# A transformer's attention with undivided probabilities: where the norms and the inverse row sums are applied

## The chip, the cores and the metric

The kernel runs on the 8 cores of one Trainium2 chip. The time is that of the slowest core, in microseconds of the device. Each of the 4 batches goes to two cores, which repeat its work up to the last product and each work out half of its columns. A core has five engines that run side by side and meet at semaphores: TensorE (PE in the rows), VectorE (DVE), ScalarE (ACT), GpSimd (POOL) and SyncE (SP), whose queue starts the transfers of the weights.

## The reference

A cross attention and a causal attention come first (not touched by the change), then six layers of a local transformer on 128 rows of 512 values per batch. What matters of one layer, with 16 heads of 64 and one window of 128 rows:

```python
qkv = shift_tokens(x) @ Wqkv
q = l2norm(q) * qs;  k = l2norm(k) * ksc          # per row and head
q = q * cos * scale + rotate_half(q) * sin * scale
k = k * cos / scale + rotate_half(k) * sin / scale
sim = jnp.einsum('bhwie,bhwje->bhwij', bq, bk2) * 8.0      # causal mask
attn = jax.nn.softmax(sim, -1)
x = (attn @ v) @ Wo + x
xs = shift_tokens(x)
xn = layernorm(xs) * g + b
a, gate = jnp.split(xn @ W1 + b1, 2, -1)
x = (a * gelu(gate)) @ W2 + b2 + x
```

## The kernel before

**Stages.** A layer takes about 80 us. Its attention works on two halves of the heads, `a` = 0 and 1, of 8 heads each, and within a half on groups `g` of 4 heads. PE makes the products k0, q0, k1, q1 (index `r` = 0 to 3), v0 and v1, each 128 x 512. Weights of Wqkv and W1 are split into a high part (ACT, line 1188) and a low part (DVE, line 1193, one instruction for a quarter of a chunk of weights), and such a product is three matmuls for each quarter (lines 1718, 1719, 1726). Then comes the out product with Wo (line 1705, "wo"), a shift of the rows by one (line 1841), the layer norm, three gate and three value products, and three products with W2.

**Norms.** For each `r`, ACT copies the product (`rows`, line 1324) and squares it, DVE sums the squares (`sums`, 1502) and scales the sums (`halve`, 1508), ACT makes a first inverse norm (`norms`, 1331 and 1335), and DVE refines it in three small steps (`newton1` to `newton3`, 1523, 1527, 1531). Beside that DVE multiplies by the cosines (`straight`, 1492), POOL by the sines (`sines`, 1437), and DVE adds both (`rotate`, 1517 and 1518). The keys are multiplied by their inverse norm on POOL (`keys`, 1447), the queries on DVE (`scale`, 1211). Only then does PE turn queries and keys of a half (`turn`, 1798). DVE copies the turned queries to `qT` (`queries`, 1484), ACT the turned keys to `kD` (ACT's `keys`, 1344 and 1345), and PE makes the scores (1807 is the mask, 1813 the products).

**Softmax.** For a group, DVE takes the row maxima (`max`, 1537) and negates them (`negate`, 1542), ACT makes the exponentials with their row sums, one instruction for a head (`exp`, 1355), DVE inverts the sums (`invert`, 1547) and divides the probabilities (`divide`, 1552, 128 x 512). PE turns the divided probabilities (`turn_probs`, 1821), ACT copies the first group (`probs`) and DVE the second (1557), PE multiplies by v (`values`, 1834), and the mixed values are copied to `mixT` (`mix`: ACT, at line 1308, for three groups, DVE, 1564, for the last). `out` 0 and `out` 1 are the two halves of the Wo product.

**Order.** The order on each engine is written out by hand in `ATTENTION_PE`, `ATTENTION_ACT`, `ATTENTION_DVE` and `ATTENTION_POOL`; every engine takes its list strictly in order. The splits of the weights stand in these lists as `("split", place)`, and `SPLIT_HI` and `SPLIT_LO` say which chunks and quarters go to which place. Chunks 0 to 5 of a layer are Wqkv, 6 and 7 Wo, 8 to 13 the gate and value products, 14 to 16 W2, and 17 on belong to the next layer. Weights lie in a ring of 12 chunks; SP starts the load of a chunk when the chunk that had its slot has been used.

**Warm-up matmuls.** Behind `out` 1 PE runs 12 matmuls whose result nobody reads (`keep_clock`, line 1687), while DVE and ACT make the layer norm (lines 1573 to 1602), and then turns the normed rows (1866).

## Time and profile before

| | |
|---|---|
| median of 3 runs | 673.33 us (667.3 to 677.09) |
| profiled execution, slowest core | 671.82 us, span 669.7 us |
| spans of the 8 cores | 655.3 to 669.7 us |
| mean granted TensorE clock | 0.957 (slowest core) to 0.971 |
| busy share of PE, DVE, ACT, POOL | 88%, 69%, 55%, 12% |
| HBM read | 113.89 MB, 170 GB/s over the span |
| six layers of the transformer | 188 us to the end, about 80 us each |

A busy share is an average over stages. In the attention the engines hand small pieces of work to each other, so there the times at which each step starts say more than the shares do. The clock is a mean; in a short stretch it is read from the row of that stretch.

### The profile page before, as it was taken

Reading aid. Unit: us, or ns where it says so; the run is one execution under the profiler, and the core shown is the slowest. Engines: PE = TensorE matmul, PEld = TensorE weight load, DVE = VectorE, ACT = ScalarE, POOL = GpSimd, SP = SyncE. Lnnn points to the kernel's source line nnn. Section 1 sums busy time; section 2 is a strip of 40 time slices with the busy share of each in tenths; the row PEclk is TensorE's granted clock in tenths of the full one; section 3 lists DMA queues with packets and bytes.
Section 4 is the critical chain, followed back from the end, with each engine's and each line's share of the span. In section 5 each row is a group of like instructions: output and inputs, shape, how many; then the busy total and the mean of one; then the engine's idle time right before and its main releaser. Section 6 shows DMA issues by size and latency. Waiting matters only on the chain.

```text
span 669.7 us, 9541 instructions; the slowest of 8 cores (655.3 to 669.7 us)
## 1 busy us (share of the span) xinstructions
PE 586.3 (88%) x3389; PEld 451.7 (67%) x3389; DVE 464.7 (69%) x930; ACT 368.8 (55%) x818; POOL 82.3 (12%) x79
## 2 busy tenths in 40 slices
PE   8999888998888789788898789977899878997878
PEld 4787655766666559666596558865588655876657
DVE  3756775865649775587858976679666887758760
ACT  3423685874447646466465836467364674556611
POOL 0100000005443000230004100031000400022000
PEclk8999898999989899978999989989899898998899
DMA  7416999957839347993499946896379944996000
GB/s 212 120 33 134 220 227 237 272 190 249 242 72 301 134 131 174 307 297 117 153 238 314 283 131 200 209 294 212 126 210 279 304 131 136 211 327 208 1 0 8
DMA packets 71835, 128.00 MB, mean 191 GB/s; under 512 B 7527, under 2 KB 20905, under 8 KB 70350
## 3 DMA queue, kind: packets, MB, share of 16 engines
q1 hardware_dynamic: 71790, 127.41, 67.0%
q8 instruction: 27, 0.44, 0.3%
q14 instruction: 18, 0.15, 0.1%
HBM read 113.89 MB, written 0.13 MB: 170 GB/s over the span
## 4 chain that ended last, share of the span: by engine, by line
PE 35%; DVE 21%; DMA 11%; issue 4%; ACT 1%; DVEq 0%; ACTq 0%
PE proj L1718 6%; PE proj L1719 6%; PE proj L1726 6%; DMA ring_raw<-in_L_ffn_W_dram 5%; PE proj L1705 3%; PE score L1705 3%; DVE ring_raw_as L1193 3%; DMA more<-in_L_ffn_W_dram 3%; DMA late<-in_L_ffn_W_dram 3%; DVE prob L1552 2%; DVE rowmax L1537 2%; DVE qkv_rows L1211 2%; DVE late_lo L1193 2%; PE proj L1687 2%; PE score L1813 2%
## 5 line engine op out<-in xcount | busy, mean ns | idle before, releaser
L1718 PE MATMUL proj<-ring_hi,xt 128*128 128x512 f32 (+1 forms) x288 | 115.2, 401 | 1.4 <-ACT xt L1308 0.5
L1193 DVE TENSOR_TENSOR ring_raw_as<-ring_raw,ring_hi 128x512 fp32r<-128x512 f32 (+1 forms) x152 | 88.9, 647 | 0.0
L1726 PE MATMUL proj<-ring_hi,xt 128*128 128x512 f32 (+1 forms) x288 | 76.1, 383 | 0.0
L1437 POOL TENSOR_TENSOR turned_half<-straight,cur_tab 128x512 f32<-128x512 f32 x24 | 37.4, 1569 | 312.4 <-ACT straight L1324 312.4
L1188 ACT CAST ring_hi<-ring_raw 128x1024 fp32r<-128x1024 f32 (+1 forms) x76 | 72.2, 991 | 6.0 <-DMA ring_raw<-in_L_ffn_W_dram 5.9
L1719 PE MATMUL proj<-ring_raw_as,xt 128*128 128x512 f32 (+1 forms) x176 | 68.2, 388 | 0.0
L1718 PEld LDWEIGHTS proj<-ring_hi,xt 128*128 128x128 f32 x288 | 56.0, 194 | 16.5 <-issue 4.0
L1726 PEld LDWEIGHTS proj<-ring_hi,xt 128*128 128x128 f32 x288 | 53.3, 191 | 9.3
L614 DVE TENSOR_REDUCE chunkmax<-score_a 128x1 f32<-128x512 f32 x64 | 43.4, 687 | 16.8 <-PE score_a L788 16.7
L1193 DVE TENSOR_TENSOR late_lo<-late,ring_hi 128x512 fp32r<-128x512 f32 (+1 forms) x88 | 53.0, 660 | 0.0
L494 ACT ACTIVATE prob_a<-score_a,rowmax_a 128x512 f32<-128x512 f32 x64 | 43.7, 692 | 12.2 <-DVE rowmax_a L618 12.2
L1188 ACT CAST ring_hi<-late 128x1024 fp32r<-128x1024 f32 (+1 forms) x44 | 43.1, 1013 | 2.0 <-DMA late<-in_L_ffn_W_dram 1.9
L1620 DVE TENSOR_TENSOR prob<-proj,straight 128x512 f32<-128x512 f32 (+1 forms) x18 | 11.4, 633 | 45.4 <-ACT straight L1387 17.1
L822 PE MATMUL turn_a<-ident,prob_a 128*128 128x128 f32 x256 | 41.7, 287 | 0.8 <-DVE probT_a L637 0.4
L1719 PEld LDWEIGHTS proj<-ring_raw_as,xt 128*128 128x128 f32 x176 | 34.2, 194 | 5.7
L1394 ACT COPY hidT<-turnb 128x512 f32<-128x512 f32 (+1 forms) x18 | 9.3, 516 | 51.1 <-PE turnb L1885 51.1
L822 PEld LDWEIGHTS turn_a<-ident,prob_a 128*128 128x128 f32 x256 | 30.3, 145 | 10.5 <-issue 6.9
L1355 ACT ACTIVATE prob<-score,negmax 128x128 f32<-128x128 f32 x96 | 34.2, 376 | 4.3 <-DVE negmax L1542 3.8
L301 POOL TENSOR_TENSOR ring_raw_as<-ring_raw,ring_hi 128x1024 fp32r<-128x1024 f32 x7 | 18.2, 2608 | 140.2 <-ACT ring_hi L471 140.2
L1719 PE MATMUL proj<-late_lo,xt 128*128 128x512 f32 (+1 forms) x88 | 34.4, 391 | 0.0
L1798 PE MATMUL turnb<-ident,qkv_rows 128*128 128x128 f32 x96 | 15.3, 312 | 19.4 <-DVE qkv_rows L1211 19.4
L1308 ACT CAST xt<-turnb 128x256 fp32r<-128x256 f32 x24 | 8.6, 373 | 39.3 <-PE turnb L1866 14.6
(251 smaller groups left out, 1266.0 us busy)
## 6 DMA issues: line engine op xcount, KB each, us to landing
ring_raw<-in_L_ffn_Wqkv_dram SPq DMA_DIRECT2D x24, 1024.0 KB, 7.6
ring_raw<-in_L_ffn_W_dram SPq DMA_DIRECT2D x18, 1024.0 KB, 17.6
late<-in_L_ffn_W_dram SPq DMA_DIRECT2D x12, 1024.0 KB, 15.8
late<-in_L_ffn_Wqkv_dram SPq DMA_DIRECT2D x10, 1024.0 KB, 7.7
ring_raw<-in_L_ffn_Wo_dram SPq DMA_DIRECT2D x6, 1024.0 KB, 12.1
ring_raw<-in_L_ffn_W_dram SPq DMA_DIRECT2D x8, 684.0 KB, 15.0
late<-in_L_ffn_Wo_dram SPq DMA_DIRECT2D x5, 1024.0 KB, 16.8
ring_raw_as<-ring_hi SPq DMA_DIRECT2D x16, 256.0 KB, 8.3
```

Source lines behind the costliest of these rows:

```text
L301: ops.tensor_tensor(slot_lo[c][:, cols], slot_raw[c][:, cols], slot_hi[c][:, cols].bitcast(F32), ALU.subtract).then_inc(done, 1)
L494: nc.scalar.activation(prob[:, h % 2, 512 * c:512 * c + 512], score_bank(h, c), ACT.Exp, bias=rowmax[:, h % 2:h % 2 + 1], accum_out=sums[: ...
L614: nc.vector.tensor_reduce(chunkmax[:, h % 2, c:c + 1], score_bank(h, c), AX.X, ALU.max).then_inc(chunkmax_ready, 1)
L822: ins = nc.tensor.transpose(turnb[:, c % 2, t * P:(t + 1) * P], prob[:, h % 2, at:at + P], ident[:])
L1188: nc.scalar.copy(hi[high_slot(g)][:, ts, 0:n], raw[g % RING][:, ts, 0:n]).then_inc(hi_ready.sem, 1)
L1193: nc.vector.tensor_tensor(piece(lo, g, t), piece(raw, g, t), piece(hi, g, t).bitcast(F32), ALU.subtract).then_inc(lo_ready.sem, 1)
L1355: ins = nc.scalar.activation(prob[:, a, h], score[:, h], ACT.Exp, bias=negmax[:, a, h:h + 1], accum_out=psums[:, a, h:h + 1])
L1437: nc.gpsimd.tensor_tensor(turned_half[:, r % 2].rearrange("p (h d) -> p h d", h=HALF), straight[:, r % 2].rearrange("p (h d) -> p h d", h= ...
L1705: ins = nc.tensor.matmul(dst, rows(t)[r], raw[g % RING][r, t, cols], start=first and t == 0, stop=last and t == count - 1)
L1718: nc.tensor.matmul(dst, high(t)[r], hi[high_slot(g)][r, t, cols], start=first and t == 0, stop=False)
L1719: nc.tensor.matmul(dst, high(t)[r], lo[g % RING][r, t, cols], start=False, stop=False)
L1726: ins = nc.tensor.matmul(dst, low(t)[r], hi[high_slot(g)][r, t, cols], start=False, stop=last and t == count - 1)
```

## The change

Four things change in each of the six layers.

1. The queries are no longer multiplied by their inverse norm. Instead the inverse norm of the query row multiplies the score inside the exponential, as ACT's `scale` operand, and the negated maximum is multiplied by it too. The keys are scaled on DVE, not on POOL.
2. The probabilities are not divided. PE turns them as they are. The inverse row sums are spread by PE over 64 rows of a bank per head (`turn_sums`: the sums as stationary operand, the identity as moving operand), ACT copies that bank to `turned_half` (`sums`), and DVE multiplies the mixed values by it as it takes them out of their bank (`divided_mix`, 128 x 512, one for a half of the heads, where four copies of 128 x 256 were).
3. The 24 low quarters of a layer that DVE splits behind the scores stand at other places: 2, 3, 2, 3, 8 and 6 at max0, max1, div1, p1, wo and ln before; 2, none, 1, 7, 3 and 11 now.
4. The 12 warm-up matmuls become 4, 3 and 2, with a wait for the layer norm's variance and one for its inverse root between them.

```diff
-WARM = 12
+WARM_LN = (4, 3, 2)
...
-SPLIT_LO = {"x": [(5, 0), (5, 1), (5, 2), (5, 3)], "max0": [(8, 0), (8, 1)], "max1": [(8, 2), (8, 3), (9, 0)],
-    "div1": [(9, 1), (9, 2)], "p1": [(9, 3), (10, 0), (10, 1)], "wo": [(10, 2), (10, 3), (11, 0), (11, 1), (11, 2), (11, 3),
-    (12, 0), (12, 1)], "ln": [(12, 2), (12, 3), (13, 0), (13, 1), (13, 2), (13, 3)], "g0": [(17, 0), (17, 1)],
+SPLIT_LO = {"x": [(5, 0), (5, 1), (5, 2), (5, 3)], "max0": [(8, 0), (8, 1)], "div1": [(8, 2)],
+    "p1": [(8, 3), (9, 0), (9, 1), (9, 2), (9, 3), (10, 0), (10, 1)], "wo": [(10, 2), (10, 3), (11, 0)],
+    "ln": [(11, 1), (11, 2), (11, 3), (12, 0), (12, 1), (12, 2), (12, 3), (13, 0), (13, 1), (13, 2), (13, 3)],
+    "g0": [(17, 0), (17, 1)],
...
-    ("values", 0, 0), ("values", 0, 1), ("turn_probs", 1, 0), ("turn_probs", 1, 1), ("out", 0), ("values", 1, 0),
-    ("values", 1, 1), ("out", 1))
+    ("turn_sums", 0), ("values", 0), ("turn_probs", 1, 0), ("turn_probs", 1, 1), ("out", 0), ("turn_sums", 1),
+    ("values", 1), ("out", 1))
...
-    ("keys", 1), ("exp", 0, 1), ("probs", 0), ("exp", 1, 0), ("values", 1),
-    ("exp", 1, 1), ("split", "v1"), ("mix", 0, 0), ("mix", 0, 1), ("probs", 1), ("split", "p1"), ("mix", 1, 0), ("split", "wo"))
+    ("values", 1), ("keys", 1), ("exp", 0, 1), ("probs", 0), ("exp", 1, 0),
+    ("sums", 0), ("exp", 1, 1), ("split", "v1"), ("probs", 1), ("sums", 1), ("split", "p1"), ("split", "wo"))
...
-    ("newton2", 1), ("newton3", 1), ("scale", 0), ("sums", 2), ("halve", 2), ("queries", 0), ("straight", 2),
+    ("newton2", 1), ("keys", 0), ("newton3", 1), ("sums", 2), ("halve", 2), ("queries", 0), ("straight", 2),
     ("sums", 3), ("newton1", 2), ("rotate", 2), ("newton2", 2), ("halve", 3), ("straight", 3),
-    ("max", 0, 0), ("newton1", 3), ("newton3", 2), ("newton2", 3), ("negate", 0, 0), ("newton3", 3), ("rotate", 3),
-    ("scale", 1), ("max", 0, 1), ("negate", 0, 1), ("invert", 0, 0), ("divide", 0, 0), ("queries", 1), ("split", "max0"),
-    ("max", 1, 0), ("negate", 1, 0), ("invert", 0, 1), ("divide", 0, 1),
-    ("max", 1, 1), ("negate", 1, 1), ("probs", 0), ("split", "max1"), ("invert", 1, 0), ("divide", 1, 0),
-    ("invert", 1, 1), ("divide", 1, 1), ("split", "div1"), ("probs", 1), ("split", "p1"), ("mix", 1, 1), ("split", "wo"))
-ATTENTION_POOL = (("sines", 0), ("sines", 1), ("keys", 0), ("sines", 2), ("sines", 3), ("keys", 1))
+    ("max", 0, 0), ("newton1", 3), ("newton3", 2), ("newton2", 3), ("negate", 0, 0), ("keys", 1), ("newton3", 3), ("rotate", 3),
+    ("max", 0, 1), ("negate", 0, 1), ("queries", 1), ("split", "max0"),
+    ("max", 1, 0), ("negate", 1, 0), ("invert", 0), ("max", 1, 1), ("negate", 1, 1), ("probs", 0), ("mix", 0),
+    ("invert", 1), ("split", "div1"), ("probs", 1), ("split", "p1"), ("mix", 1), ("split", "wo"))
+ATTENTION_POOL = (("sines", 0), ("sines", 1), ("sines", 2), ("sines", 3))
...
                     ins = nc.scalar.activation(prob[:, a, h], score[:, h], ACT.Exp, bias=negmax[:, a, h:h + 1],
+                                               scale=rnorm[:, 2 * a + 1, h:h + 1],
                                                accum_out=psums[:, a, h:h + 1])
...
+            def turned_sums(a):
+
+                turned_high(l, f"r{a}", turned_half[:, a], bank(f"r{a}")[:], turn_read_act)
...
+            def scaled_keys(a):
+
+                r = 2 * a
+                dve.wait_ge(rotated.sem, rotated.at(l, r + 1))
+                dve.wait_ge(newton_done.sem, newton_done.at(l, r + 1))
+                rows = krow[:, a].rearrange("p (h d) -> p h d", h=HALF)
+                nc.vector.tensor_tensor(rows, rows, rnorm[:, r].unsqueeze(2).to_broadcast([P, HALF, DH]),
+                                        ALU.mult).then_inc(k_scaled.sem, 1)
...
+                dve.wait_ge(newton_done.sem, newton_done.at(l, 2 * a + 2))
+                nc.vector.scalar_tensor_tensor(out=negmax[:, a, hs], in0=rowmax[:, hs], scalar=-1.0, in1=rnorm[:, 2 * a + 1, hs],
+                                               op0=ALU.mult, op1=ALU.mult).then_inc(negmax_ready.sem, 1)
+
+            def reciprocals(a):
+                dve.wait_ge(probs_ready.sem, probs_ready.at(l, 2 * a + 2))
+                nc.vector.reciprocal(rsums[:, a], psums[:, a]).then_inc(recip_ready.sem, 1)
...
+            def divided_mix(a):
+
+                dve.wait_ge(turned.sem, turned.at(l, turn_no[f"m{a}"] + 1))
+                dve.wait_ge(turn_read_act.sem, turn_read_act.at(l, TURN_ACT.index(f"r{a}") + 1))
+                nc.vector.tensor_tensor(mixT[:, 4 * a:4 * a + 4], bank(f"m{a}").rearrange("p (h t) -> p h t", h=4),
+                                        turned_half[:, a].rearrange("p (h t) -> p h t", h=4), ALU.mult).then_inc(turn_read_dve.sem, 1)
...
-                pe.wait_ge(q_scaled[a].sem, q_scaled[a].at(l, 1))
+                pe.wait_ge(rotated.sem, rotated.at(l, 2 * a + 2))
...
-                pe.wait_ge(probs_normed.sem, probs_normed.at(l, 2 * a + g + 1))
+                pe.wait_ge(probs_ready.sem, probs_ready.at(l, 2 * a + g + 1))
...
+            def turn_sums(a):
+
+                dst = turn_bank(l, f"r{a}")
+                pe.wait_ge(recip_ready.sem, recip_ready.at(l, a + 1))
+                for h in range(HALF):
+                    r = DH * (h % 2)
+                    k = h // 2
+                    ins = nc.tensor.matmul(dst[r:r + DH, k * P:(k + 1) * P], rsums[:, a, h:h + 1].to_broadcast([P, DH]), ident[:],
+                                           start=True, stop=True)
+                ins.then_inc(turned.sem, 1)
...
+            def values(a):
                 pe.wait_ge(v_ready.sem, v_ready.at(l, a + 1))
-                dst = turn_bank(l, f"m{a}{'ab'[g]}")
-                if g == 0:
-                    pe.wait_ge(turn_read_act.sem, turn_read_act.at(l, TURN_ACT.index(f"p{a}a") + 1))
-                else:
-                    pe.wait_ge(turn_read_dve.sem, turn_read_dve.at(l, TURN_DVE.index(f"p{a}b") + 1))
...
+                    pe.wait_ge(turn_read_dve.sem, turn_read_dve.at(l, TURN_DVE.index(f"m{a}") + 1))
...
-            keep_clock(out_of("h0"), WARM)
+            keep_clock(out_of("h0"), WARM_LN[0])
+            pe.wait_ge(stats_ready.sem, stats_ready.at(l, 2))
+            keep_clock(out_of("h0"), WARM_LN[1])
+            pe.wait_ge(rstd_ready.sem, rstd_ready.at(l, 1))
+            keep_clock(out_of("h0"), WARM_LN[2])
...
```

DVE, from the end of `rotate` 1 to the copy of the turned queries, before:

```order
L1518 TENSOR_TENSOR qkv_rows<-qkv_rows,turned_half 128x8x32
L1523 TENSOR_TENSOR step_tmp<-rnorm 128x8
L1531 SCALAR_TENSOR_TENSOR rnorm<-step_tmp,rnorm 128x8
L1527 TENSOR_TENSOR step_tmp<-step_tmp,ss 128x8
L1531 SCALAR_TENSOR_TENSOR rnorm<-step_tmp,rnorm 128x8
L1211 TENSOR_TENSOR qkv_rows<-qkv_rows,rnorm 128x512
L1502 TENSOR_REDUCE ss<-prob 128x8
L1508 TENSOR_SCALAR ss<-ss 128x8
L1484 COPY qT<-turnb 128x512
```

and now (line 1486 is the scaling of the keys):

```order
L1507 TENSOR_TENSOR qkv_rows<-qkv_rows,turned_half 128x8x32
L1512 TENSOR_TENSOR step_tmp<-rnorm 128x8
L1520 SCALAR_TENSOR_TENSOR rnorm<-step_tmp,rnorm 128x8
L1516 TENSOR_TENSOR step_tmp<-step_tmp,ss 128x8
L1486 TENSOR_TENSOR qkv_rows<-qkv_rows,rnorm 128x512
L1520 SCALAR_TENSOR_TENSOR rnorm<-step_tmp,rnorm 128x8
L1491 TENSOR_REDUCE ss<-prob 128x8
L1497 TENSOR_SCALAR ss<-ss 128x8
L1467 COPY qT<-turnb 128x512
```

The first 128x512 product was that of the queries and is that of the keys; it stands ahead of the last `newton3`, not behind it.

DVE, from the last divisions to the first addition to X, before:

```order
L1547 RECIPROCAL rsums<-psums 128x4
L1552 TENSOR_TENSOR prob<-prob,rsums 128x512
L1547 RECIPROCAL rsums<-psums 128x4
L1552 TENSOR_TENSOR prob<-prob,rsums 128x512
L1193 TENSOR_TENSOR late_lo<-late,ring_hi 128x512 x2
L1557 COPY probT<-proj 128x512
L1193 TENSOR_TENSOR late_lo<-late,ring_hi 128x512 x3
L1564 COPY mixT<-turnb 128x256
L1193 TENSOR_TENSOR late_lo<-late,ring_hi 128x512 x6
L1193 TENSOR_TENSOR late_lo<-late,ring_hi 128x342 x2
L1573 TENSOR_TENSOR X<-score,X 128x256
```

and now, from the last maxima on (1541 is the copy of turned probabilities, 1547 the division of the mixed values):

```order
L1526 TENSOR_REDUCE rowmax<-score 128x4
L1532 SCALAR_TENSOR_TENSOR negmax<-rowmax,rnorm 128x4
L1541 COPY probT<-turnb 128x512
L1547 TENSOR_TENSOR mixT<-turnb,turned_half 128x512
L1537 RECIPROCAL rsums<-psums 128x8
L1192 TENSOR_TENSOR ring_raw_as<-ring_raw,ring_hi 128x512
L1541 COPY probT<-proj 128x512
L1192 TENSOR_TENSOR ring_raw_as<-ring_raw,ring_hi 128x512
L1192 TENSOR_TENSOR late_lo<-late,ring_hi 128x512 x6
L1547 TENSOR_TENSOR mixT<-turnb,turned_half 128x512
L1192 TENSOR_TENSOR late_lo<-late,ring_hi 128x512 x3
L1557 TENSOR_TENSOR X<-score,X 128x256
```

Eight splits stood between the last `mixT` and the addition to X; three do now. The two divisions of `prob` and the separate `mixT` copy are gone.

PE, from the second group of turned probabilities of the first half to those of the second half, before:

```order
L1821 MATMUL turnb<-ident,prob 128x128 [waits probs_normed,turn_read_dve]
L1821 MATMUL turnb<-ident,prob 128x128 x3
L1834 MATMUL turnb<-probT,qkv_rows 64x128 [waits turn_read_act,v_ready]
L1834 MATMUL turnb<-probT,qkv_rows 64x128 x3
L1834 MATMUL turnb<-probT,qkv_rows 64x128 [waits turn_read_dve,turn_read_act,v_ready]
L1834 MATMUL turnb<-probT,qkv_rows 64x128 x3
L1821 MATMUL proj<-ident,prob 128x128 [waits probs_normed,v_ready]
L1821 MATMUL proj<-ident,prob 128x128 x3
L1821 MATMUL proj<-ident,prob 128x128 [waits probs_normed,v_ready]
```

and now:

```order
L1805 MATMUL turnb<-ident,prob 128x128 [waits probs_ready,turn_read_dve]
L1805 MATMUL turnb<-ident,prob 128x128 x3
L1815 MATMUL turnb<-ident,rsums 64x128 [waits recip_ready,turn_read_act]
L1815 MATMUL turnb<-ident,rsums 64x128 x7
L1828 MATMUL turnb<-probT,qkv_rows 64x128 [waits turn_read_act,v_ready]
L1828 MATMUL turnb<-probT,qkv_rows 64x128 x3
L1828 MATMUL turnb<-probT,qkv_rows 64x128 [waits turn_read_dve]
L1828 MATMUL turnb<-probT,qkv_rows 64x128 x3
L1805 MATMUL proj<-ident,prob 128x128 [waits probs_ready,v_ready]
L1805 MATMUL proj<-ident,prob 128x128 x3
L1805 MATMUL proj<-ident,prob 128x128 [waits probs_ready,v_ready]
```

The turned probabilities wait for the exponentials alone, and 8 small matmuls on the sums stand ahead of the values.

## Rows read from the trace of the kernel before

**Rows 1.** Timeline of PE, layer 2: start us, us, engine, line, what [idle before, releaser].

```profile
366.71 1.09 PE L1798 MATMUL turnb<-ident,qkv_rows 128*128 128x128 f32 x8 [1.81 <-DVE qkv_rows L1211]
...
370.41 0.39 PE L1807 MATMUL score<-mask,ident 128*128 128x512 bf16 x1
...
375.32 1.04 PE L1798 MATMUL turnb<-ident,qkv_rows 128*128 128x128 f32 x8
...
384.81 0.63 PE L1821 MATMUL proj<-ident,prob 128*128 128x128 f32 x4 [1.96 <-DVE prob L1552]
...
386.09 1.89 PE L1705 MATMUL score<-ring_raw,mixT 128*128 128x256 f32 x8
...
389.64 1.09 PE L1834 MATMUL turnb<-probT,qkv_rows 128*64 128x128 f32 x16
390.86 1.97 PE L1705 MATMUL score<-ring_raw,mixT 128*128 128x256 f32 x8
...
396.05 0.70 PE L1841 MATMUL score<-X,shiftm 128*128 128x256 f32 x2 [1.93 <-DVE X L1573]
...
397.02 4.44 PE L1687 MATMUL proj<-mask,ident 128*128 128x512 bf16 x12
401.30 0.60 PE L1866 MATMUL turnb<-ident,turned_half 128*128 128x128 f32 x4
```

**Rows 2.** Timeline of DVE, layer 2.

```profile
363.86 1.05 DVE L1531 SCALAR_TENSOR_TENSOR rnorm<-step_tmp,rnorm 128x8 f32<-128x8 f32 x1
365.01 1.64 DVE L1211 TENSOR_TENSOR qkv_rows<-qkv_rows,rnorm 128x512 f32<-128x512 f32 x1
...
367.28 0.53 DVE L1508 TENSOR_SCALAR ss<-ss 128x8 f32<-128x8 f32 x1
...
391.12 4.54 DVE L1193 TENSOR_TENSOR late_lo<-late,ring_hi 128x512 fp32r<-128x512 f32 x8
...
399.79 0.88 DVE L1602 SCALAR_TENSOR_TENSOR turned_half<-turned_half,rstd,bB 128x256 f32<-128x256 f32 x2
...
408.30 0.69 DVE L1620 TENSOR_TENSOR prob<-proj,straight 128x512 f32<-128x512 f32 x1 [1.68 <-issue]
```

**Rows 3.** Timeline of POOL, layer 2.

```profile
364.84 2.95 POOL L1437 TENSOR_TENSOR turned_half<-straight,cur_tab 128x512 f32<-128x512 f32 x2
```

**Rows 4.** Timeline of ACT, layer 2.

```profile
368.88 0.58 ACT L1345 COPY kD<-turnb 64x512 f32<-64x512 f32 x1
...
377.59 0.37 ACT L1355 ACTIVATE prob<-score,negmax 128x128 f32<-128x128 f32 x1
...
381.63 0.40 ACT L1355 ACTIVATE prob<-score,negmax 128x128 f32<-128x128 f32 x1
```

**Rows 5.** Timeline of PE, the same steps in layers 1, 3 and 5.

```profile
287.37 1.97 PE L1798 MATMUL turnb<-ident,qkv_rows 128*128 128x128 f32 x8 [6.06 <-DVE qkv_rows L1211]
...
292.98 0.39 PE L1807 MATMUL score<-mask,ident 128*128 128x512 bf16 x1
...
445.46 1.97 PE L1798 MATMUL turnb<-ident,qkv_rows 128*128 128x128 f32 x8 [4.02 <-DVE qkv_rows L1211]
...
605.37 1.92 PE L1798 MATMUL turnb<-ident,qkv_rows 128*128 128x128 f32 x8 [3.40 <-DVE qkv_rows L1211]
...
610.69 0.39 PE L1807 MATMUL score<-mask,ident 128*128 128x512 bf16 x1
```

**Rows 6.** Timeline of PE, first out product of layer 1.

```profile
308.78 3.45 PE L1705 MATMUL score<-more,mixT 128*128 128x256 f32 x8
```

**Rows 7.** Windows: us; busy PE, PEld, DVE, ACT, POOL (x instructions); PEclk, DMA share, GB/s.

```profile
308.00:312.00 4.00, 3.81 (x13) 3.21 (x13) 3.65 (x7) 2.48 (x3) 0.00 (x0) 0.57 0.03 7
```

**Rows 8.** Groups of ACT's instructions: busy us, mean ns | idle before.

```profile
L1335 ACT ACTIVATE rnorm<-lnbuf,half_log 128x8 f32<-128x8 f32 x24 | 7.2, 301 | 0.8
...
L1331 ACT ACTIVATE lnbuf<-ss 128x8 f32<-128x8 f32 x24 | 5.0, 207 | 15.5 <-DVE ss L1508 15.5
```

**Rows 9.** Waits of ACT in the six layers: us in total, times, longest.

```profile
ACT ring_hi L1188 <- DMA ring_raw<-in_L_ffn_W_dram: 5.9, 3, 4.6
```

70 lines of the change are left out of this document (16 added, 54 removed).

## The prediction

> **What bounds the kernel now.** The change touches only the attention and the layer norm of the six layers, so I read the timelines of one layer first, then the same steps in the others. In layer 2, PE waits at four places inside them [rows 1]: 1.81 us before it turns the queries and keys of the first half, for the scaling of the queries on DVE; then, between the turn of the second half (375.32) and the first out product (386.09), several times for the divided probabilities, the longest 1.96; 1.93 before the shift, for the addition to X; and at 397.02 it runs the 12 warm-up matmuls until 401.30. ACT and DVE hand each other short steps meanwhile. So the path through this part is the chain exponentials, DVE, PE, and not the throughput of one engine. In the feed-forward part PE runs without a gap, and nothing of its work changes.
>
> Two things multiply the waits. The scaling of the queries takes 1.64 us where a product of the same shape takes 0.69 [rows 2]: POOL's two multiplications by the sines, 2.95 us together, run at that time [rows 3], and the last small step of the norms before it takes 1.05 for the same reason. And after long waits PE works at 1.2 GHz: in layers 1, 3 and 5 the turn of 8 squares takes 1.92 to 1.97 us against 1.09, and from the turn to the scores it takes 5.61 and 5.32 us in layers 1 and 5 against 3.70 in layer 2 [rows 1, 5]; the first 8 out products of layer 1 take 3.45 against 1.89 [rows 1, 6], at a mean granted clock of 0.57 [rows 7].
>
> **The change, part by part.** Times are relative to the rows of layer 2, then carried to the others.
>
> *Norms.* PE no longer waits for scaled queries but for scaled keys, which DVE makes ahead of the last small step: from about 363.85, where the 1.05 us step stands now [rows 2], for the 0.61 us by which such a product moves the next instruction, to 364.5. PE's product ends at 364.9 (366.71 less 1.81), so its wait of 1.81 goes. It does not all come back. POOL's sines start when the keys' product lets them and hold up DVE's last small step and `halve` (0.53 us for 8 numbers a row now, 367.28 [rows 2]) as they do today, and behind `halve` ACT makes the norm and the turned keys, which end at 369.46 now [rows 4]. I put these 0.5 us earlier, at 368.95, so that the scores start at 369.0, not 370.41: 1.4 us. Layer 0 is like layer 2. In layers 1, 3, 4 and 5 a late split of weights on ACT shifts the whole chain, the wait is 6.06, 4.02, 2.46 and 3.40 us (three of them in [rows 5]), and the chain gives 2.2 us at the turn in each. In layers 3 to 5 less than 2 us of wait are left, as in layer 2 now, after which PE is still at 2.4 GHz; so the 1.4 to 1.6 us of slow work go too, but the turned keys then bound the scores at 4.3 us behind the turn: 3.1, 3.2 and 3.3 us. Layer 1 keeps 3.9 us of wait and, I take it, the slow clock: 2.2. **Sum 14.6 us.**
>
> *From the second turn to the first out product*, 10.77 us now [rows 1]. The copies of the keys end and the exponentials start 2.27 us behind the turn (377.59), a group takes 1.4, and the last group starts at 381.63 [rows 4]. New on this chain: each exponential has a second operand per row. A short ACT instruction without one takes 207 ns, with one 301 [rows 8], so I take 0.09 us for each of the 96, 0.37 a group, with nothing as the other end. Then turn and out product: exponentials to 4.0 us behind the turn, second scores 5.2, turned probabilities 5.65, `turn_sums`. That last is 8 matmuls of the shape of the values, 16 of whose records take 1.05 us from start to end of issue (1.09 [rows 1]): to 6.7. ACT copies them to 7.3, then makes the last group (1.4 and 0.37) to 9.1; PE turns it at once, 0.45 and a hand-over of 0.1, since DVE's divisions and the three splits between them are gone: 9.65. Gain 1.1 a layer, **6.6 us in all**. The division of the mixed values, 0.69 us as a product from PSUM of that shape takes at 408.30 [rows 2], lies beside ACT's last group.
>
> *The clock in the first out product.* Layers 0, 1, 3 and 5 run it slowly, 1.1 to 1.6 us over the 1.89 of layer 2; layer 1 is the row shown. With no wait above 1.4 us ahead of it I take it as fast: **5.3 us**.
>
> *From the out product to the shift*, 9.96 us now. New on the path: `turn_sums` 1, 1.05 us; and the second half's product waits for one division of 0.69 and two hand-overs of 0.05 behind all values, where the first group's copy is hidden now: it starts 1.7 us later. But eight splits (4.54 us [rows 2]) stand ahead of the addition to X; with three it is done 2.4 us behind the start of the second product, before PE reaches the shift at 3.0 (of 5.19 now, 390.86 to 396.05). Gain 5.19 less 3.03 less 1.7: 0.5, **3 us in all**. The seven splits now ahead of that division end about 0.3 us before it is wanted.
>
> *Warm-up.* In layers 2, 3 and 4 the 12 matmuls run slowly and end 1.0 us behind the first normed half, which is ready at 400.25 (399.79 and half of 0.88 [rows 2]), while PE turns at 401.30. The last two of the new order end earlier: 0.9 each, **2.6 us**.
>
> *Costed at nothing.* Five more splits follow the layer norm, 2.7 us of DVE. They stand ahead of the first product with the gelu, at 408.30, where DVE idles 1.68 us [rows 2]; that is then 1.0 us late, and PE turns its result only behind the next product, 2 us on. If that cover were gone, 1 us a layer. POOL's keys go from POOL, where nothing waits for them ahead of DVE's own step. No transfer is added; SP's loads follow PE's products.
>
> **Sum:** 14.6 + 6.6 + 5.3 + 3 + 2.6 = 32 us from 671.8 us, the profiled execution: 639.8. The median shown is 1.5 higher, so **641 us**.
>
> **A rule against one term.** The keys' product on DVE escapes POOL only because it starts some 0.3 us before ACT's copy lets POOL begin. Were POOL first, it would take 1.64 instead of 0.69 [rows 2], 0.95 a layer, 5.7 us: 647. Rows 2 and 3 show the held instruction, not the rule behind it. The Trainium skill, SBUF — State Buffer, section "Who interferes with whom", says that VectorE with two SBUF inputs and GpSimd share a port pair that the first to issue keeps for its whole instruction. By that rule the order of those 0.3 us decides, and the outcome is 641 or 647 with nothing between.
>
> **Rivals.**
> - *The clock takes back what the waits give* (21%). The sum spends about 12 us on work that returns to 2.4 GHz (5.3, 2.6, and 4.6 in layers 3 to 5). For it: in layers 2 to 4 the clock fell after one wait of 1.93 us. The new order leaves several pauses of about 1 us, and in the layer norm 9 warm-up matmuls with pauses where 12 ran on end. Losing 12 us gives 653; with 1 us more at the start of each feed-forward part, 659.
> - *The weights become the bound* (6%). ACT waited 4.6 us for a transfer in layer 1, 5.9 in three waits on that buffer [rows 9]. But the transfers idle in the later attention, 0.03 of their time at 308 to 312 us [rows 7], and the late chunk is loaded off PE's feed-forward products, which do not move. If the early half of the gain were lost, 14.6 us, the time is 656.
> - *Slower than before* (3%): TensorE stays at 1.2 GHz. A stretch of x us of work at 2.4 GHz takes 2x; in one layer some 17 of the 26 us from the second turn (375.32) to the turned normed rows (401.30) are PE work, and the first feed-forward products follow. The gain of 5.3 a layer is used up once 5.3 us more of such work are slow; with 9 us, the kernel is at 671.8 - 32 + 54 = 694, or 695 beside the median. The slow stretches seen now end after some 4 us, which speaks against it.
> - *POOL first* (10%): 647, worked out above.
>
> **How the numbers follow.** The forecast has 60%, its own range 632 to 650: the second operand at nothing gives 4.4 us more (two groups a layer on the chain), and the terms of 2.6 to 5.3 us may each fail. The range of 8 in 10 reaches into the first rival: 630 to 659. A change of 2%, 13.5 us, is about what a measurement of this kernel can tell. Faster than 659.9 is all of the forecast, POOL first, most of the first two rivals: 0.87; within 2% 0.10; slower 0.03.
>
> **What would show it.** PE waits below 2 us at the first turn in all layers but 1; the 128x512 product on the keys at 0.69, not 1.64; exponentials at 0.46 instead of 0.37; turn to out product 9.7 us, out product to shift 9.5; a mean granted clock above 0.957. Wrong it would be if the clock falls below that, if the wait before `mixT` is over 1.7 us, or if PE waits for hidden rows in the feed-forward part.

## The result and the profile after

The changed kernel takes 639.37 us (median of four runs, 637.94 to 696.18), the kernel before 675.21 us (four runs, 667.3 to 717.76). The ratio is 0.9531, 95% interval 0.9416 to 0.9646. In part of the runs of every kernel some cores show a lower granted clock (here about 0.94 or less, where 0.98 is usual) and end some 10 us later or more: ratios leave out most such runs, and *spans* and steps below are means over the cores at the usual clock alone (0.97 and more; 0.95 and more in the kernels made from the one before and in the one without warm-up). The profiled execution took 638.09 us. From its page, and the clock of the slowest core:

```profile
span 636.3 us, 9865 instructions; the slowest of 8 cores (626.2 to 636.3 us)
...
PE 573.4 (90%) x3563; PEld 450.3 (71%) x3563; DVE 444.6 (70%) x900; ACT 378.2 (59%) x812; POOL 65.5 (10%) x67
...
PE 51%; DMA 6%; ACT 5%; DVE 5%; issue 2%; DVEq 0%; ACTq 0%
...
L1346 ACT ACTIVATE prob<-score,negmax,rnorm 128x128 f32<-128x128 f32 x96 | 42.9, 465 | 0.7 <-DVE negmax L1532 0.5
```

```profile
core 2: 636.3 us, clock 0.984
```

Of the chain of work that ended last DVE had 21% before and has 5% now; the clock of the eight cores was 0.957 to 0.971 and is 0.981 to 0.989. PE has 174 more instructions and is busy 13 us less, since fewer of them run at 1.2 GHz.

Layer 2 on PE, beside [rows 1]. Columns: start, duration (us), engine, line, operation, tiles, count, and in brackets the idle time before.

```profile
354.81 1.06 PE L1782 MATMUL turnb<-ident,qkv_rows 128*128 128x128 f32 x8 [0.40 <-issue]
...
358.47 0.39 PE L1791 MATMUL score<-mask,ident 128*128 128x512 bf16 x1
358.91 1.10 PE L1797 MATMUL score<-kD,qT 128*128 128x256 f32 x4
...
363.70 1.04 PE L1782 MATMUL turnb<-ident,qkv_rows 128*128 128x128 f32 x8
...
369.51 1.09 PE L1815 MATMUL turnb<-ident,rsums 128*64 128x128 f32 x16
...
373.15 0.63 PE L1805 MATMUL proj<-ident,prob 128*128 128x128 f32 x4 [1.09 <-ACT prob L1346]
373.62 1.89 PE L1689 MATMUL score<-ring_raw,mixT 128*128 128x256 f32 x8
...
380.02 1.97 PE L1689 MATMUL score<-ring_raw,mixT 128*128 128x256 f32 x8 [0.89 <-DVE mixT L1547]
...
383.12 0.59 PE L1835 MATMUL score<-X,shiftm 128*128 128x256 f32 x2
```

The waits of 1.81, 1.96 and 1.93 us are now 0.40, 1.09 and none; a wait of 0.89 ahead of the second half's out product is new, for the division of the mix. The row of the first turn names no releaser for its 0.40, but the keys' product on DVE ends 0.1 us ahead of it. DVE and ACT in the same layer, beside [rows 2] and [rows 4]:

```profile
354.02 0.69 DVE L1486 TENSOR_TENSOR qkv_rows<-qkv_rows,rnorm 128x512 f32<-128x512 f32 x1
354.62 1.24 DVE L1520 SCALAR_TENSOR_TENSOR rnorm<-step_tmp,rnorm 128x8 f32<-128x8 f32 x1
```

```profile
358.18 0.58 ACT L1336 COPY kD<-turnb 64x512 f32<-64x512 f32 x1
...
370.66 0.58 ACT L1299 COPY turned_half<-turnb 128x512 f32<-128x512 f32 x1 [0.57 <-PE turnb L1815]
371.14 0.46 ACT L1346 ACTIVATE prob<-score,negmax,rnorm 128x128 f32<-128x128 f32 x1
...
372.45 0.47 ACT L1346 ACTIVATE prob<-score,negmax,rnorm 128x128 f32<-128x128 f32 x1
```

The keys' product takes 0.69 us, in all 12 places; the small step behind it, for which PE no longer waits, is now the one that POOL holds up (1.24).

To compare the kernels I took six points in each layer from PE's timeline, and averaged the steps between them over the six layers and the cores. A step is from the first instruction of one point to that of the next: start of the layer (the first turn of X), first turn of queries and keys, second turn, first out product, shift, first turn of the normed rows, next layer; the last step of the last layer goes to the end of the execution. "Six layers" is six times their sum. All but the column *span* (all runs) is from one execution of each kernel.

| us in a layer | cores | start to turn 0 | to turn 1 | to out product | to shift | to normed rows | to next | six layers | span |
|---|---|---|---|---|---|---|---|---|---|
| before | 8 | 15.63 | 9.34 | 10.92 | 10.77 | 4.86 | 27.51 | 474.1 | 657.2 to 658.9 on three chips |
| changed | 8 | 13.38 | 8.95 | 9.92 | 9.50 | 4.47 | 27.88 | 444.5 | 630.3 |
| norms back | 8 | 15.49 | 9.27 | 9.20 | 9.50 | 4.44 | 27.73 | 453.7 | 641.2 |
| splits back | 5 | 13.53 | 8.98 | 9.92 | 11.10 | 4.55 | 27.86 | 455.7 | 642.3 |
| before, splits alone | 4 | 15.51 | 9.25 | 10.92 | 9.09 | 4.47 | 27.82 | 462.3 | 650.3 |
| keys on POOL | 4 | 13.76 | 8.85 | 9.92 | 9.50 | 4.44 | 27.88 | 446.1 | 632.3 |
| constant scale | 6 | 13.31 | 8.95 | 9.19 | 9.50 | 4.47 | 27.82 | 439.4 | 626.0 |
| 12 warm-up in a block | 8 | 13.31 | 8.92 | 9.92 | 9.50 | 4.47 | 27.81 | 443.5 | 631.7 |
| no warm-up | 6 | 13.30 | 8.93 | 9.92 | 9.50 | 4.47 | 29.39 | 453.0 | 639.7 |
| before, busy PE | 8 | 15.23 | 9.11 | 10.77 | 9.96 | 4.85 | 27.70 | 465.8 | 652.9 |

From the second turn to the normed rows, kernels that share the code agree within 0.1 us a step. The first step is less exact: where a transfer of weights is late, ACT's split and with it the norms are late, by up to some 4 us in a layer, and differently on each core. On undisturbed layers it is 14.56 us before and 12.68 after, with 8.60 and 8.82 us to the second turn.

### The profile page after: what moved, and what is told of

It reads as the page before. It is cut to its first block, busy times and chain, and to the rows that moved or that the text cites. A ratio compares the mean times of both kernels' runs of the same rounds, so it can differ in the third digit from the quotient of the medians.

```text
span 636.3 us, 9865 instructions; the slowest of 8 cores (626.2 to 636.3 us)
## 1 busy us (share of the span) xinstructions
PE 573.4 (90%) x3563; PEld 450.3 (71%) x3563; DVE 444.6 (70%) x900; ACT 378.2 (59%) x812; POOL 65.5 (10%) x67
## 4 chain that ended last, share of the span: by engine, by line
PE 51%; DMA 6%; ACT 5%; DVE 5%; issue 2%; DVEq 0%; ACTq 0%
PE proj L1702 9%; PE proj L1703 9%; PE proj L1710 9%; PE proj L1689 6%; PE score L1689 6%; ACT prob L1346 3%; DMA ring_raw<-in_L_ffn_W_dram 3%; DMA more<-in_L_ffn_W_dram 3%; PE score L1797 3%; PE turnb L1815 2%; PE turnb L1782 2%; PE proj L1718 1%; PE turnb L1880 1%; PE turnb L1828 1%; PE score L1791 1%
## 5 line engine op out<-in xcount | busy, mean ns | idle before, releaser
L1702 PE MATMUL proj<-ring_hi,xt 128*128 128x512 f32 (+1 forms) x288 | 113.8, 396 | 1.1 <-ACT xt L1299 0.5
L1710 PE MATMUL proj<-ring_hi,xt 128*128 128x512 f32 (+1 forms) x288 | 75.3, 380 | 0.0
L1428 POOL TENSOR_TENSOR turned_half<-straight,cur_tab 128x512 f32<-128x512 f32 x24 | 35.4, 1482 | 311.5 <-ACT straight L1315 311.5
L1703 PE MATMUL proj<-ring_raw_as,xt 128*128 128x512 f32 (+1 forms) x176 | 66.4, 378 | 0.0
L1702 PEld LDWEIGHTS proj<-ring_hi,xt 128*128 128x128 f32 x288 | 55.2, 192 | 15.8 <-issue 3.5
L1710 PEld LDWEIGHTS proj<-ring_hi,xt 128*128 128x128 f32 x288 | 52.6, 188 | 9.2
L1346 ACT ACTIVATE prob<-score,negmax,rnorm 128x128 f32<-128x128 f32 x96 | 42.9, 465 | 0.7 <-DVE negmax L1532 0.5
L1604 DVE TENSOR_TENSOR prob<-proj,straight 128x512 f32<-128x512 f32 (+1 forms) x18 | 11.4, 631 | 30.6 <-ACT straight L1378 14.3
L1797 PE MATMUL score<-kD,qT 128*128 128x256 f32 x96 | 25.5, 388 | 4.4 <-ACT kD L1336 4.2
```

The lines of the kernel that those rows point to most:

```text
L1346: ins = nc.scalar.activation(prob[:, a, h], score[:, h], ACT.Exp, bias=negmax[:, a, h:h + 1], scale=rnorm[:, 2 * a + 1, h:h + 1], accum_ou ...
L1428: nc.gpsimd.tensor_tensor(turned_half[:, r % 2].rearrange("p (h d) -> p h d", h=HALF), straight[:, r % 2].rearrange("p (h d) -> p h d", h= ...
L1702: nc.tensor.matmul(dst, high(t)[r], hi[high_slot(g)][r, t, cols], start=first and t == 0, stop=False)
L1703: nc.tensor.matmul(dst, high(t)[r], lo[g % RING][r, t, cols], start=False, stop=False)
L1710: ins = nc.tensor.matmul(dst, low(t)[r], hi[high_slot(g)][r, t, cols], start=False, stop=last and t == count - 1)
L1797: ins = nc.tensor.matmul(score[:, 2 * h:2 * h + 2].rearrange("p h t -> p (h t)"), qT[:, h], kD[:, h].rearrange("p e t -> p (e t)"), start= ...
```

## The experiments

Each kernel ran beside the kernel before on one chip, and its ratio is to that.

**The norms put back.** Diff against the changed kernel, in the orders (the scaling of the queries and POOL's multiplication are as before, the exponential has no `scale`):

```diff
-("newton2", 1), ("keys", 0), ("newton3", 1), ("sums", 2)
+("newton2", 1), ("newton3", 1), ("scale", 0), ("sums", 2)
-ATTENTION_POOL = (("sines", 0), ("sines", 1), ("sines", 2), ("sines", 3))
+ATTENTION_POOL = (("sines", 0), ("sines", 1), ("keys", 0), ("sines", 2), ("sines", 3), ("keys", 1))
```

> The changed kernel with the norms and the order of before: POOL scales the keys behind its second sines, DVE scales the queries, the exponential has no scale operand; undivided probabilities, spread sums, splits and warm-up stay as changed. Theory (each edit moves its own piece of the chain): the wait ahead of the first turn comes back with 1.7 to 2.2 us a layer and the exponentials are at 0.37 again instead of 0.46, which gives 0.7 us a layer back between the second turn and the first out product; 7 to 14 us above the changed kernel, 645 to 652. Rival (the gain sits in the attention half and the clock, the norms only matter where weights are late): within 3 us of the changed kernel, 637 to 641. Rival (the clock): long waits at the first turn bring slow turns and slow scores too, above 655.

661.11 us (647.65 to 663.3), ratio to before 0.9754 (0.9601 to 0.9907); the changed kernel stands at 0.9531. By steps: 2.4 us a layer more up to the second turn, 0.72 less behind it, where the exponentials have one operand less: 9.2 us in six layers, and spans 10.9 longer, both in the range expected. The theory of separate pieces holds, the rival of a gain only where weights are late falls: on undisturbed layers too the first turn comes 1.9 us later. Slow work comes back with the waits: from the first turn to the scores it takes more than 4.8 us in 17 of the 48 layers (six on each of eight cores), in 19 before and in 4 in the changed kernel.

**The splits put back.** Diff against the changed kernel:

```diff
-"wo": [(10, 2), (10, 3), (11, 0)],
-"ln": [(11, 1), (11, 2), (11, 3), (12, 0), (12, 1), (12, 2), (12, 3), (13, 0), (13, 1), (13, 2), (13, 3)],
+"wo": [(10, 2), (10, 3), (11, 0), (11, 1), (11, 2), (11, 3), (12, 0), (12, 1)],
+"ln": [(12, 2), (12, 3), (13, 0), (13, 1), (13, 2), (13, 3)],
```

> The changed kernel with eight splits of weights, not three, between the division of the second half's mix and the addition to X, and six behind the layer norm. Theory: eight splits at 0.61 us from the end of the second division (1 us behind the start of the second out product) end 2.0 us later than PE wants the shift; 3.09 us from out product 1 to the shift become 5.1, 12 us in six layers, and where the wait lets the clock fall the warm-up costs up to 0.9 more in a layer: 650 to 655. Rival (the splits are cover that anyone can hide, the gain of this stretch is the clock): 638 to 642.

655.8 us, 0.9685 (0.9596 to 0.9774). One layer of it (core 5), and PE's waits for X over six layers of the slowest core (in us, times, longest):

```profile
385.11 0.70 PE L1835 MATMUL score<-X,shiftm 128*128 128x256 f32 x2 [1.44 <-DVE X L1557]
```

```profile
PE score L1835 <- DVE X L1557: 8.6, 6, 1.4
```

1.6 us a layer to the shift, not 2.0; 11 us in six layers, 9.6 of them there, and spans 12 longer. Eight splits ahead of X do set the shift.

**The splits alone.** The same two lists, moved in the kernel before.

> The kernel before with one edit of the change: three splits ahead of the addition to X and eleven behind the layer norm. Theory: PE's wait before the shift, 11.6 us in six layers, goes, and the warm-up matmuls of layers 2 to 4 run fast: 12 to 14 us under the kernel before, 661 us at 675. Rival (the shift is then held by the out product and DVE's later work, or the feed-forward part waits for the five splits that now stand behind the layer norm): under 5 us gained, 670 or more.

668.11 us against 677.1, 0.9875 (0.9717 to 1.0034), which by itself does not settle it. The steps do: 10.77 to 9.09 from out product to shift, 4.86 to 4.47 behind it, 2.1 us a layer, 12 in all; the other steps together are the same within 0.1 us, and spans are 8.6 shorter. Inside the stretch to the shift, the way from the first out product to the second went from 5.58 to 5.99 us and the rest from 5.19 to 3.10, so part of the 2.1 us came back as slow work.

**Keys on POOL.** The changed kernel, with `scaled_keys` run by POOL between its second and third `sines`, as before; the queries stay unscaled.

> The changed kernel with only the scaling of the keys moved from DVE back to POOL, between its second and third sines. The queries stay unscaled. Theory (what counts is that no query is scaled in the chain; the keys' engine matters little): POOL's product takes 1.04 us against 0.69 and ends 0.3 us later than DVE's, its later sines start 0.5 us later: 0.3 us at the first turn and up to 0.5 at the scores, 2 to 5 us in all, 640 to 643. Rival (DVE is held by POOL for the whole product and the sines behind it, as the queries' product of before was for 1.64 us): 1 us or more a layer at the turn, 6 us or more, 645 and above.

653.55 us, 0.9733 (0.9594 to 0.9872): a time above what was expected. Spans tell more here: they are 2.0 longer and the six layers 1.6, about the low end of what was expected: in undisturbed layers turn 0 comes 0.18 us later (12.86, not 12.68) and the way to the second turn is 0.25 shorter (8.57, not 8.82). POOL and DVE in layer 2 (core 2):

```profile
348.71 1.04 POOL L1438 TENSOR_TENSOR qkv_rows<-qkv_rows,rnorm 128x512 f32<-128x512 f32 x1 [1.74 <-DVE rnorm L1528]
349.71 2.53 POOL L1428 TENSOR_TENSOR turned_half<-straight,cur_tab 128x512 f32<-128x512 f32 x2
```

```profile
348.52 0.17 DVE L1524 TENSOR_TENSOR step_tmp<-step_tmp,ss 128x8 f32<-128x8 f32 x1
348.72 1.05 DVE L1528 SCALAR_TENSOR_TENSOR rnorm<-step_tmp,rnorm 128x8 f32<-128x8 f32 x1
```

A step over 8 numbers takes 1.05 us because it starts 0.01 us behind POOL's product, and ends with it. But PE waits for the keys, which POOL has at 349.75, and not for that step. So what the norms gain comes from the queries that nobody scales, not from the engine that scales the keys.

**A constant scale.** The changed kernel with one line of the exponential replaced:

```diff
-scale=rnorm[:, 2 * a + 1, h:h + 1],
+scale=0.125,
```

> The changed kernel with a constant as scale of the exponentials instead of the inverse norms of the queries (so the norm of the queries is left out of the probabilities, in part). Theory: an exponential takes 0.37 us instead of 0.46 and two groups of four stand in the chain from the second turn to the first out product: 9.20 instead of 9.92 us, 4.3 us in all, 634. Rival (ACT's groups are covered by PE): 9.9 stays, 638.

644.96 us, 0.9628 (0.9515 to 0.974), a time that shows no gain. Steps and spans do: 9.19 instead of 9.92 to the out product, 0.73 us a layer, 4.4 us on the chain, and spans 4.3 shorter. The second operand costs what was expected, twice four exponentials of 0.09 us in a layer.

**Warm-up: 12 in a block, and none.** `WARM_LN = (12, 0, 0)` and `WARM_LN = (0, 0, 0)`.

> The changed kernel with the 12 warm-up matmuls in one block as before. Theory (in the kernel before they came late only because they ran slowly behind the wait for X, and that wait is gone): they end 2.7 us behind the shift, the normed rows are still turned 4.27 us behind it, within 1 us of the changed kernel in all, but PE then waits about 1.5 us in one piece. Rival (my term of 0.9 us a layer belongs to the new blocks): the step from shift to normed rows is 5.2 us again, 5 us in all, 643.

> The changed kernel without any of the nine warm-up matmuls in the layer norm. Theory (they keep the clock): PE stands still for the 4 us from the shift to the normed rows, the clock falls, the turn of the normed rows and the first feed-forward products run at 1.2 GHz: 1 to 2 us more in a layer, 6 to 12 us above the changed kernel, 645 to 651, with a mean clock below 0.97. Rival (the warm-up is only filling): the normed rows are turned at the same 4.27 us behind the shift and the feed-forward part stays at 27.4 us in a layer: 637 to 641.

In a block: 649.63 us (638.6 to 664.15), 0.9527 (0.939 to 0.9664); no step differs by more than 0.07 us, and spans by 1.4. Without: 660.45 us against 678.98; the lowest was 657.88. The normed rows come at the same time, and the feed-forward part takes 29.39 us instead of 27.88; spans are 9.4 longer. Its PE at the start of the feed-forward part of layer 2 (core 2), and two windows (us; busy time of PE, PEld, DVE, ACT, POOL; granted clock, DMA share, GB/s), the second pair the changed kernel's:

```profile
389.06 1.09 PE L1861 MATMUL turnb<-ident,turned_half 128*128 128x128 f32 x4 [3.24 <-DVE turned_half L1586]
```

```profile
388.00:392.00 4.00, 2.94 (x9) 2.40 (x10) 3.07 (x9) 2.19 (x4) 0.00 (x0) 0.50 0.59 224
392.00:396.00 4.00, 4.00 (x13) 3.10 (x13) 4.00 (x10) 2.31 (x4) 0.00 (x0) 0.65 0.00 0
```

```profile
388.00:392.00 4.00, 4.00 (x19) 3.15 (x18) 3.77 (x8) 3.95 (x6) 0.00 (x0) 1.00 0.13 50
392.00:396.00 4.00, 4.00 (x19) 3.28 (x18) 4.00 (x10) 2.29 (x3) 0.00 (x0) 1.00 0.66 231
```

After 3.24 us of standing still the clock is 0.50, 1.2 GHz, and stays there for some 6 us of work on this core, less on others: the cost is up to 2.6 us in a layer, 1.5 in the mean. The warm-up is worth 9 us in six layers, its division into blocks nothing that these runs show.

**A busy PE in the kernel before.** PE does the values of the first half's second group four times:

```diff
-for h in range(4 * g, 4 * g + 4):
+for h in [*range(4 * g, 4 * g + 4)] * (4 if (a, g) == (0, 1) else 1):
```

> The kernel before with PE doing the second half of the first values four times (the same result written again), which fills 1.4 of the 1.96 us in which it waits for the divided probabilities ahead of the first out product; nothing else is changed. Theory (the slow clock in the first out product comes from that wait): the first out product is fast in nearly all layers, 4.8 us from it to out product 1 where the mean is 5.6 now, and the second turn to the first out product stays at 10.8 to 10.9: 4 to 5 us under the kernel before. Rival (the clock there does not depend on this wait): 5.6 stays, no gain.

Layer 1 of it (core 4), beside [rows 6]:

```profile
301.84 1.97 PE L1834 MATMUL turnb<-probT,qkv_rows 128*64 128x128 f32 x32 [0.29 <-DVE probT L1557]
304.45 0.63 PE L1821 MATMUL proj<-ident,prob 128*128 128x128 f32 x4 [0.65 <-DVE prob L1552]
...
305.73 1.89 PE L1705 MATMUL score<-more,mixT 128*128 128x256 f32 x8
```

Of the wait of 1.96 us 0.65 is left, 1.3 is filled with repeated work, and the out product takes 1.89 where layer 1 of the profiled core took 3.45. From out product to out product all 48 layers take less than 5 us, where 20 of 48 did before; the mean falls from 5.58 to 4.77, and 0.15 more is gained ahead of it: 5.8 us in six layers for nothing but keeping PE busy. Spans are 4.3 shorter (652.9, 657.2 before on this chip), while the medians, 677.65 us against 670.35 with runs of 663.79 to 684.74, do not show it. The slow clock is caused by that wait, which is shown.

**What no run separates.** The three splits at `max1` stand ahead of the last two divisions in the kernel before, and the change takes away both; no run takes away only one. DVE and ACT in layer 2 of the kernel before (core 0), ahead of PE's wait of 1.96 us and its row at 384.81 [rows 1]:

```profile
381.96 1.28 DVE L1193 TENSOR_TENSOR ring_raw_as<-ring_raw,ring_hi 128x512 fp32r<-128x512 f32 x2
383.17 0.68 DVE L1193 TENSOR_TENSOR late_lo<-late,ring_hi 128x512 fp32r<-128x512 f32 x1
...
383.97 0.69 DVE L1552 TENSOR_TENSOR prob<-prob,rsums 128x512 f32<-128x512 f32 x1
```

```profile
380.82 0.37 ACT L1355 ACTIVATE prob<-score,negmax 128x128 f32<-128x128 f32 x1
...
382.67 0.41 ACT L1355 ACTIVATE prob<-score,negmax 128x128 f32<-128x128 f32 x1
```

PE waits for the divided probabilities of the third group. Its exponentials end at 381.19, but its division stands behind the three splits and starts at 383.97. The last exponential of all ends at 383.08. An estimate from these rows: with the splits elsewhere the last inversion and division (0.9 us) would follow at once, then the turn and the out product (0.6), at about 384.7 instead of 386.09, or 9.4 us behind the second turn. The changed kernel has 9.92, and 9.19 without its second operand. So the moved splits alone may give as much of this stretch, and of the fast first out product, as the whole change does, and the undivided probabilities little; the run that would show it, the kernel before with those three splits moved, was not made.

**A better version, in three stages.** The changed profile names ACT as the chain behind the second turn: it idles 0.57 us for the spread sums and copies them for 0.48 (the rows of 370.66 and 371.14), ahead of the last exponentials. First stage, DVE makes that copy (the order of ACT, then that of DVE):

```diff
-("sums", 0), ("exp", 1, 1), ("split", "v1")
+("exp", 1, 1), ("split", "v1")
-("probs", 0), ("mix", 0),
+("probs", 0), ("spread", 0), ("mix", 0),
```

> The changed kernel with the spread inverse sums of the first half copied from PSUM by DVE instead of ACT. Theory (the last group of exponentials is the chain to the first out product): ACT now idles 0.57 us for the spread sums and copies for 0.48 before that group; without both the group ends 1.0 us earlier and the second turn to the first out product takes 8.9 instead of 9.92 us, 6 us in all: 632. Rival (DVE becomes the end: largest of the last scores, copy of the turned probabilities, copy of the sums and division stand in one queue): 9.5 to 10 us, 636 to 640.

644.53 us, 0.9558 (0.9453 to 0.9662), no gain in the time; 8.89 us instead of 9.92 to the out product, just as expected, 6.3 us in the six layers, and spans 4.1 shorter (626.2). Two more edits on top: `("keys", 0)` of ACT ahead of `("norms", 2)`, and the second division in two instructions of two head pairs each, with a signal behind the first. And a third kernel in which DVE copies one half of the second turned keys:

```diff
+if a:
+    dve.wait_ge(turned.sem, turned.at(l, turn_no[f"k{a}"] + 1))
+    nc.vector.tensor_copy(kD[64:128, :, 1, :], src[64:128]).then_inc(keys_low.sem, 1)
```

> The changed kernel once more, beside its variants on one chip: 638 to 645 us, 9.92 us from the second turn to the first out product, 6.40 to out product 1, 3.09 to the shift.

> The changed kernel with three edits: DVE copies the spread sums of the first half (as in the variant before), the first turned keys are copied ahead of the third norm's logarithm and exponential, and the second half's division is made in two halves so that out product 1 starts behind the first. Theory (each shortens the chain it stands on): 8.89 instead of 9.92 us to the first out product, up to 0.4 from the first to the second turn (8.83 now, PE waits 0.44 for the keys ahead of the scores), 0.3 at out product 1: 1.6 us a layer, 10 us in all, 630. Rival (the weights are the next bound, seen as a longer wait of ACT for a transfer and a longer first-turn wait of PE): half of it or less arrives, 634 to 640.

> As the variant with three edits, and DVE copies one half of the second turned keys while ACT copies the other. Theory (ACT is the chain from the second turn to the last exponential): the keys are there 0.35 to 0.6 us earlier and so are the last two groups: 8.4 instead of 8.89 us, 13 us in all under the changed kernel, 627. Rival (DVE's queue, the largest of the third group's scores behind two splits, takes it back): 8.9 stays.

| one chip | median us | runs | ratio to before, 95% | turn 1 to out product | to shift | six layers | span |
|---|---|---|---|---|---|---|---|
| changed, again | 644.89 | 637.59 to 704.73 | 0.9559 (0.9516 to 0.9601) | 9.93 | 9.50 | 443.7 | 629.4 |
| three edits | 634.89 | 627.39 to 642.73 | 0.9408 (0.9357 to 0.9458) | 8.89 | 9.23 | 434.1 | 620.1 |
| and the keys | 627.43 | 625.41 to 636.4 | 0.9385 (0.9348 to 0.9422) | 8.58 | 9.23 | 431.6 | 618.4 |

The last beats the changed kernel by 1.8% with intervals that do not touch; the intervals of the last two overlap, so the keys' 1.7 us of span and 2.5 of the six layers are below what the times can tell. Its core 2 in layer 2, and its page:

```profile
358.04 0.63 PE L1827 MATMUL proj<-ident,prob 128*128 128x128 f32 x4 [0.46 <-ACT prob L1350]
358.50 1.89 PE L1709 MATMUL score<-ring_raw,mixT 128*128 128x256 f32 x8
...
364.64 1.97 PE L1709 MATMUL score<-ring_raw,mixT 128*128 128x256 f32 x8 [0.62 <-DVE mixT L1562]
```

```profile
span 623.6 us, 9871 instructions; the slowest of 8 cores (612.6 to 623.6 us)
```

Waits of 1.09 and 0.89 became 0.46 and 0.62. The keys on DVE gave 0.31 us a layer, not 0.5: a copy of 64 rows takes 0.69 there against ACT's 0.58, behind the queries' copy, and PE still waits 0.5 for it. The rival, that the weights take half of the gain, is not seen in these two kernels (9.6 and 12.1 us under the changed kernel in six layers, spans 9.3 and 11.0; 10 and 13 expected).

## Why the prediction was right, and where its steps were not

641 us were predicted, 639.37 measured; the profiled executions differ by 33.7 us, 32 predicted. The sum by its terms, once for the two slowest cores and once as the mean of all eight of both profiled executions:

| us in six layers | predicted | slowest cores | mean of eight |
|---|---|---|---|
| norms, to the second turn | 14.6 | 19.1 | 15.8 |
| second turn to first out product | 6.6 | 6.15 | 6.0 |
| clock in the out product, and to the shift | 8.3 | 8.3 | 7.6 |
| warm-up, shift to normed rows | 2.6 | 3.1 | 2.3 |
| normed rows to next layer | 0 | -1.3 | -2.2 |
| ahead of the six layers | 0 | -1.9 | 2.4 |

That the total is met within 2 us is in part luck: misses of either sign stand in it, and the two slowest cores differ from the mean by more than most terms.

- **Norms, 14.6 us to the scores: near, with one step off.** Measured 20.6 us to the scores on the slowest cores, 17.4 in the mean. Layer 2 is as forecast (13.23 instead of 14.65 us from its start to the turn, 3.66 from there to the scores' first row). But that row is the mask; the products behind it wait for the turned keys, which end at 358.76, 3.95 us behind the turn. They were put at 368.95 in the old layer and come, counted from the start of the layer, 0.3 us later. This step was missed: from the scores to the second turn it takes 5.2 us instead of 4.9, 1.5 us in six layers. With the keys on POOL it is 4.9 again. The rest of the difference on the slowest cores is late weights and the clock in layer 0, whose first products ran at a mean granted clock of 0.63 before and 1.00 after, ahead of any changed code; five other cores of the changed kernel start slowly there too, as all eight did before. The wait of layer 1 is 3.07, predicted 3.9, and its turn is partly slow, as taken:

```profile
280.33 1.36 PE L1782 MATMUL turnb<-ident,qkv_rows 128*128 128x128 f32 x8 [3.07 <-issue]
```

- **The second turn to the first out product, 6.6 us: the size right, the cause not separated.** 6.15. In layer 2 it is 9.92 us where 9.65 was put together: the last group of exponentials starts 7.44 us behind the turn, not 7.3, takes 1.78 as expected, and PE starts to turn its result 0.23 later, not 0.1. That the gain still fits comes from the old kernel, which took 10.94 in the mean of the profiled core and not layer 2's 10.77. The prediction names "DVE's divisions and the three splits between them" together; which of the two gives the gain is open, as said above.
- **The clock in the first out product, 5.3 us, and out product to shift, 3 us: right, and that the wait makes the slow clock is shown.** The profiled core took 5.69 us from out product to out product before, and 4.77 is what it takes when fast (the busy PE): 5.5 us. The rest, 9.96 to 9.50 us a layer, is 2.8. It is 6.40 and 3.10 us in each layer now, 9.5 as forecast.
- **Warm-up, 2.6 us: the size right, the cause wrong.** 3.1 measured. The prediction gave it to the new order of the warm-up matmuls ("The last two of the new order end earlier"). Twelve in a block do as well in the changed kernel, and the splits alone bring the old kernel from 4.86 to 4.47 with its block of 12. The matmuls came late before because they ran slowly behind the wait for X; the splits removed that wait.
- **Nothing for the five splits behind the layer norm: the cover held.** From the normed rows to the next layer, layers 1 to 4 take 27.34 to 27.39 us on all eight cores, against 27.31 to 27.39 before. Layer 0 differs between cores (29.1 to 32.0 us, 29.1 to 30.6 before) and is 1.1 us longer in the mean; the cause stays open.
- **A wait in the last layer, in no term.** Behind its normed rows the last layer takes 27.56 to 27.87 us on six of the eight cores, and 26.3 on the other two as on all before. On the slowest core:

```profile
606.76 1.26 POOL L1440 TENSOR_TENSOR X<-X,OUTER 128x512 f32<-128x512 f32 x1 [29.36 <-DVE turned_half L1572]
606.85 1.19 DVE L1580 SCALAR_TENSOR_TENSOR rstd<-step_tmp,rstd 128x1 f32<-128x1 f32 x1
...
608.70 1.09 PE L1861 MATMUL turnb<-ident,turned_half 128*128 128x128 f32 x4 [1.69 <-DVE turned_half L1586]
```

  POOL's product over X starts 0.09 us ahead of a DVE step that takes 0.16 us in layer 2, and that step ends with it. PE waits 1.69 us for the normed rows, not 0.65, and from 608 to 614 us the granted clock is 0.66 and 0.74. So on six cores the first rival came true in one place, for 1.3 us. Before, two of the eight cores had this wait, and on neither did the last layer take longer.
- **POOL first, the rival of 5.7 us.** It did not happen: DVE's product of the keys starts at 354.02, 0.5 us ahead of POOL's sines, and takes 0.69 in each of 12 places:

```profile
354.50 2.60 POOL L1428 TENSOR_TENSOR turned_half<-straight,cur_tab 128x512 f32<-128x512 f32 x2 [2.18 <-ACT straight L1315]
```

  What is held is the small step behind it, issued 0.12 us after POOL's: 1.24 us. The trace agrees with the Trainium skill, SBUF — State Buffer, section "Who interferes with whom", by which the order of issue decides which of the two is blocked, and for the whole of the other's instruction. With the keys on POOL the same step took 1.05 and PE was not late for it; in the last layer PE was. So the price is only paid where PE waits for the held instruction. For the keys' product itself being held, 0.95 us a layer, no run was made.
- **The clock takes back (21%), TensorE stays slow (3%).** Neither, but for the last layer: 0.984 against 0.957. Without warm-up much of the first would have come: 9 us, at a clock of 0.957 to 0.971.

The time of the second operand, taken as 0.09 us from two short instructions, is 465 less 376 ns, 0.089. The Trainium skill, ScalarE: Activation LUTs, section "What ACT_TABLE_LOAD costs", has about 93 ns for each `[128,1]` pointer operand of an ACTIVATE; the trace agrees.

## What to carry to other kernels

A row factor need not be multiplied into the rows that the next engine waits for: it can go into the scale of a later activation, and an inverse sum into the small product behind the matmul; what counts is which instruction leaves the chain, not how many are saved. Before an instruction is taken out of a chain, look at what stands ahead of it in its engine's list: moving work that nobody waits for may give the same. A wait of 2 us on PE can cost more than its length, since the work behind it may run at 1.2 GHz: price a wait together with that work, and count on a later wait to take some of it back. Where medians scatter, compare the steps of a layer, and the spans of the cores that ran at the same clock: edits of 2 to 6 us in a kernel of 640 were plain there and invisible in the medians.
